# Order of the key and value projections of a context set in an eight-core Perceiver layer

## The chip, the cores and the metric

The program runs on the eight cores of one Trainium2 chip; each core computes the attention of all 16 batches for its own share of the output and exchanges nothing with the others. A core has five engines with a queue each: TensorE (PE, matmuls), VectorE (DVE), ScalarE (ACT), GpSimd (POOL) and SyncE (SP, which issues most DMAs). Every queue is worked off in program order, and engines wait for each other through semaphores. The metric is the device time of the slowest core, in microseconds (us).

## The reference, cut to what matters

```python
x = x + xattn(layernorm(x), ctx, ctx, mask, ...)   # the part that is changed
x = x + ssm(layernorm(x), ...)                     # a selective scan
x = x + guided_attention(layernorm(x), ...)

def xattn(query, key, value, mask, wq, bq, wk, bk, wv, bv, wo, bo):
    Q, K, V = proj(query, wq, bq), proj(key, wk, bk), proj(value, wv, bv)   # 16 heads of 16
    scores = einsum('bhqd,bhkd->bhqk', Q, K) / sqrt(16)
    scores = where(mask == 0, -1e9, scores)
    return einsum('bhqk,bhkd->bhqd', softmax(scores), V) @ wo + bo
```

x is (16, 64, 256), ctx (16, 1024, 256), the mask (16, 64, 1024). In these inputs only the last 256 keys of a batch can be unmasked, so the fast path projects and attends those alone; a flag made from the mask sends the program to a general path otherwise.

## The kernel before, in words

Four batches make a set, so a set has 4 x 256 = 1024 context columns, in two halves of 512. The keys and values of a set are eight units of projection: ("k", c, n) makes the keys of feature half c for context half n, six matmuls of 512 columns; ("v", j) makes the values of batch j of the set, twelve matmuls of 256 columns. Values 0 and 1 read the first context half, 2 and 3 the second. Each product is taken in three parts, from a high and a low part of the context (`ch`, `cl`) and of the weights. `KV_ORDER` (L67) is the order of the eight units; unit v is unit v % 8 of set v // 8.

The attention itself is worked in 32 groups, eight per set (feature half, then batch); two groups are a duo. The five engines each have a loop over the groups g, here called steps:

- TensorE (L1654): transposes of group g (L1585), on even g the scores of the next duo (L1569), the weighted sum of group g - 1 (L1599), on even g the turned inverses of duo g/2 - 1 (L1607), then unit g + 5 (`AHEAD`).
- ScalarE (L780): the high part of the keys of unit g + 4, if it is a key unit (`key_high`, L747), the exponentials of group g + 1 (`exp`, L754), the copies of the transposes of group g (`turned`, L762).
- VectorE (L1151): evacuation of unit g + 4 (`kv_evac`; of a key unit it is the low part, L1043, and waits for `key_high`; of a value unit a copy, L1048), the mask on the scores of group g + 2 (`masked`, L1060), on even g the three operations of `attended` (L1072 to L1078), and at some steps a cast of the next context half (`context_high`, L1003).
- GpSimd (L604), per duo d: on the first duo of a set the low part of the next set's first half (`context_low`, L536, waits for the cast) and, in sets 1 and 2, the mask of the next set (`mask_values`, L578), then `spread_inverse(d)` (L599), which the turned inverses of duo d on TensorE wait for. On the third duo it makes the low part of the second half.
- SyncE loads a context half again when its low part has been made.

All units but two share one PSUM bank, so a unit waits until the one before it has been evacuated (`wait(pe, kv_ready, v)` in `kv_unit`). The cast overwrites `ch`, so it waits until the last unit that reads the old half is through (`kv_mm` in `context_high`). Ahead of the loop stands a start-up in which units 0 to 4 alternate with layer norm and the queries.

Of the kernel before, what the change touches and what calls it, by code (L numbers as in the profile page):

```python
# [56 lines left out]
SETS = B // SB  # L57
PG = PAIRS // NC
GS = NC * SB
# [3 lines left out]
UNITS = 8  # L63
MC = ROWS // P


KV_ORDER = (("k", 0, 0), ("v", 0), ("k", 0, 1), ("v", 1), ("k", 1, 0), ("v", 2), ("k", 1, 1), ("v", 3))  # L67
AHEAD = 5


# [7 lines left out]
def build(nc, x, ctxT, ctx_tail, mask, mask_head, mask_tail, wq, wk, wv, wo, bo, winT, wxT, a_log, woutT, wqkv, wproj, bproj,  # L78
          vecs, consts, out):
    stack = ExitStack()  # L80
    with stack:
# [224 lines left out]
        ch_ready, cl_ready = sem("ch_ready"), sem("cl_ready")  # L306
# [7 lines left out]
        kv_mm, kv_ready = sem("kv_mm"), sem("kv_ready")  # L314
# [43 lines left out]
        def wait(eng, s, value):  # L358

            if value > 0:  # L360
                eng.wait_ge(s, value)
# [13 lines left out]
        def keys_step(s, c, n):  # L375

            return UNITS * s + KV_ORDER.index(("k", c, n)) + 1

# [336 lines left out]
        def _(act):  # L715
# [23 lines left out]
            def key_high(v):  # L739

                s, r = v // UNITS, v % UNITS
                if KV_ORDER[r][0] == "v":
                    return
                _, c, n = KV_ORDER[r]
                act.wait_ge(kv_mm, v + 1)
                wait(act, s_mm, GS // 2 * (s - 1))
                act.activation(KH[s % 2][:, c, HALF * n:HALF * n + HALF], unit_bank(v), ACT.Identity,  # L747
                               bias=vec[:, V_BK + c:V_BK + c + 1]).then_inc(kh_ready, 1)
# [26 lines left out]
            ln_evac(0, 3)  # L775
            exp(0)
            queries(1)
            key_high(2)
            key_high(4)
            for g in range(GROUPS):  # L780

                if g == HINT_AT:
# [159 lines left out]
        def _(dve):  # L942
# [55 lines left out]
            dve.tensor_scalar(bq_n[:, :], vec[:, V_BQ:V_BQ + NC], -SCALE, None, ALU.mult).then_inc(eps_ready, 1)  # L998
            def context_high(s, h):

                wait(dve, kv_mm, UNITS * (s - 1) + (5, 8)[h] if s > 0 else 0)
                dve.wait_ge(ctx_in[h], 16 * (s + 1))
                dve.tensor_copy(ch[h][:, :, :], ctx_t[h]).then_inc(ch_ready, 1)  # L1003

# [18 lines left out]
            def pair_queries(c):  # L1023

                dve.wait_ge(q_ready, c + 1)
                q = QF[:, c, 0:SB * S].rearrange("p (b q) -> p b q", b=SB)
                high, low = ([t[:, c, 0:SB, a, :] for a in range(2)] for t in (QPH, QPL))
                for a in range(2):
                    dve.tensor_scalar(high[a], q, par_of[:, a:a + 1], None, ALU.mult).then_inc(qp_first, 1)
                for a in range(2):  # L1030
                    dve.wait_ge(qp_first, 4 * c + a + 1)
                    dve.scalar_tensor_tensor(low[a], q, par_of[:, a:a + 1], high[a].bitcast(F32), ALU.mult, ALU.subtract
                                             ).then_inc(qp_first, 1)

            def kv_evac(v):

                s, r = v // UNITS, v % UNITS
                ps = unit_bank(v)
                if KV_ORDER[r][0] == "k":
                    _, c, n = KV_ORDER[r]  # L1040
                    cols = slice(HALF * n, HALF * n + HALF)
                    dve.wait_ge(kh_ready, 4 * s + NC * c + n + 1)
                    dve.scalar_tensor_tensor(KL[s % 2][:, c, cols], ps, vec[:, V_BK + c:V_BK + c + 1],  # L1043
                                             KH[s % 2][:, c, cols].bitcast(F32), ALU.add, ALU.subtract).then_inc(kv_ready, 1)
                else:
                    j = TK * KV_ORDER[r][1]
                    dve.wait_ge(kv_mm, v + 1)
                    dve.tensor_copy(V[s % 2][:, j:j + TK, :].rearrange("p k d -> p (k d)"), ps).then_inc(kv_ready, 1)  # L1048

            def masked(g):  # L1050

                s, c, j = group(g)
                dve.wait_ge(s_mm, g // 2 + 1)
                if g % GS == 0:
                    dve.wait_ge(msk_ready, s + 1)

                wait(dve, t_mm, 2 * (g - 1))
                dve.memset(gate[:, g % 2:g % 2 + 1], 0.0).then_inc(gate_step, 1)
                for k in range(PG):
                    dve.tensor_tensor_reduce(SM[g % 2][:, k, :], ps_s[k][:, TAIL * (g % 2):TAIL * (g % 2) + TAIL],  # L1060
                                             msk_b[s % 2][:, TAIL * j:TAIL * j + TAIL], 1.0, 3.0e38, ALU.add, ALU.min,
                                             least(g, k)).then_inc(sm_ready, 1)
# [80 lines left out]
            masked(0)  # L1143
            kv_evac(1)
            masked(1)
            pair_queries(1)
            kv_evac(2)
            kv_evac(3)
            kv_evac(4)
            context_high(1, 0)  # L1150
            for g in range(GROUPS + 1):  # L1151
                s, i = g // GS, g % GS

                if 0 < g and g - 1 + AHEAD < SETS * UNITS:
                    kv_evac(g - 1 + AHEAD)
                if g % 2 == 1:
                    inverse_sums(g // 2)
                if g == FLAG_AT:
                    write_flag()
                if g + 2 < GROUPS:  # L1160
                    masked(g + 2)
                if g >= 2 and g % 2 == 0:
                    attended(g // 2 - 1)

                if i == GS - 1 and s + 2 < SETS:
                    context_high(s + 2, 0)
                if i == 3 and s + 1 < SETS:
                    context_high(s + 1, 1)
                if g == 1:
                    mask_values(1)  # L1170
                if g in HEAD_AT:
                    join_head(HEAD_AT.index(g))
                if g == FLAG_AT - 3:
                    raise_flag()
                if 0 <= g - WO_AT < SETS - 1:
                    add_attention(g - WO_AT)
                    x1_stats(g - WO_AT)
                if g == HINT_AT:
                    ahead = dve.mark_branch_hint_location()
                if g == GROUPS - 1:  # L1180
                    general = load_flag(dve)
                if g == GROUPS:
                    add_last(NT - 2)
# [308 lines left out]
        def _(pe):  # L1492
# [41 lines left out]

            def kv_unit(v):
                s, r = v // UNITS, v % UNITS
                if r in (0, 2):

                    pe.wait_ge(cl_ready, 2 * s + r // 2 + 1)

                wait(pe, kv_ready, v - 1 if v < AHEAD else v)
                if KV_ORDER[r][0] == "k":
                    _, c, n = KV_ORDER[r]
                    u = NC * c + n
                else:
                    c, n, u = None, None, 4 + KV_ORDER[r][1]
                project_kv(u, c, n, unit_bank(v), (wkh, wkl, wvh, wvl), (ch, cl), kv_mm)
# [99 lines left out]
            kv_unit(1)  # L1647
            scores(0)
            ln_transposes(0, XN, (2, 3))
            queries(1)  # L1650
            kv_unit(2)
            kv_unit(3)
            kv_unit(4)
            for g in range(GROUPS + 1):  # L1654
# [382 lines left out]
```

## Time and profile before

| | us |
|---|---|
| median of 3 runs (lowest to highest) | 254.03 (236.14 to 254.41) |
| profiled execution | 236.28 |
| its span, slowest core (all cores 230.7 to 234.5) | 234.5 |
| TensorE busy | 217.9 (93%) |
| VectorE busy | 185.6 (79%) |
| ScalarE busy | 158.5 (68%) |
| GpSimd busy | 101.1 (43%) |
| chain that ended last: PE, DVE, ACT | 73%, 11%, 6% |

The profile is of one execution on its slowest core. The chain that ended last is followed back from the last instruction, at each step to what released it. A busy share is a mean over the whole span; the loop over the groups lies between about 31 and 146 us. The granted clock is TensorE's, as a share of full speed.

### The profile page before, as it was taken

To read this page: it belongs to the slowest core of one execution; us is meant where nothing else is said; L and a number is where in the kernel's file an instruction comes from. 1 tells how busy PE (TensorE), PEld (TensorE's weight loads), DVE (VectorE), ACT (ScalarE), POOL (GpSimd) and SP (SyncE) were. 2 spreads that over 40 slices of the span, in tenths; PEclk is the share of its full clock that TensorE was granted. 3 is DMA by queue.
4 is the path that set the end of the run, shared out by engine and by line. 5 is a ranking of instruction groups with operands and counts; after the bars stand their busy time and mean duration, and the time that the engine had idled before them with its cause. 6 is when DMAs were issued, how large, how long until landed. Compare 5 with 4: busy or idle time off the path is not lost.

```text
span 234.5 us, 5762 instructions; the slowest of 8 cores (230.7 to 234.5 us)
## 1 busy us (share of the span) xinstructions
PE 217.9 (93%) x2092; PEld 171.2 (73%) x2092; DVE 185.6 (79%) x624; ACT 158.5 (68%) x432; POOL 101.1 (43%) x147
## 2 busy tenths in 40 slices
PE   0498999999999999999999999699999999999995
PEld 0346687888878888878888787488666888776863
DVE  1779768988888998999989796859965799854933
ACT  2317669889888898888998984358966612475220
POOL 0002229979898647987824311500025250080210
PEclk9999999999999999999999999979999999999997
DMA  5999942026020282201200000300000000000000
GB/s 141 239 268 241 316 111 92 0 92 213 18 90 1 92 224 71 70 8 62 68 3 4 1 3 3 134 7 0 0 3 0 0 0 4 0 0 3 0 3 22
DMA packets 8015, 15.29 MB, mean 65 GB/s; under 512 B 1456, under 2 KB 4912, under 8 KB 7984
## 3 DMA queue, kind: packets, MB, share of 16 engines
q1 hardware_dynamic: 7552, 14.62, 21.3%
q10 hardware_dynamic: 432, 0.27, 0.6%
q8 instruction: 18, 0.29, 0.5%
q14 instruction: 13, 0.11, 0.1%
HBM read 14.75 MB, written 0.13 MB: 63 GB/s over the span
## 4 chain that ended last, share of the span: by engine, by line
PE 73%; DVE 11%; ACT 6%; DMA 5%; issue 2%; SPq 1%; DVEq 0%; ACTq 0%
PE psT L1585 11%; PE psOK L1524 10%; PE psOK L1532 8%; PE psOK L1599 7%; PE psS L1569 6%; DMA X<-x 5%; PE psS L1784 5%; PE psT L1930 4%; PE psOK L1784 4%; PE psT L1784 2%; PE psOK L1607 2%; PE psOK L1620 2%; PE psS L1807 2%; DVE arena L1338 2%; DVE arena L961 2%
## 5 line engine op out<-in xcount | busy, mean ns | idle before, releaser
L754 ACT ACTIVATE arena<-arena 128x256 f32<-128x256 f32 x112 | 55.5, 501 | 0.7 <-DVE arena L1060 0.7
L1060 DVE CUSTOM_DVE_ANT_0 arena<-psS,arena 128x256 f32<-128x256 f32 x128 | 46.5, 418 | 4.0 <-issue 4.0
L536 POOL TENSOR_TENSOR cl<-arena,ch 128x256 fp32r<-128x256 f32 x28 | 21.4, 794 | 35.7 <-DVE ch L1003 35.7
L762 ACT COPY arena<-psT 128x512 f32<-128x512 f32 x64 | 33.7, 578 | 2.2 <-PE psT L1585 2.1
L1585 PE MATMUL psT<-cst,arena 128*128 128x128 f32 x256 | 33.3, 273 | 0.5 <-ACT arena L762 0.5
L1585 PEld LDWEIGHTS psT<-cst,arena 128*128 128x128 f32 x256 | 29.2, 140 | 3.1 <-ACT arena L762 0.8
L599 POOL TENSOR_TENSOR arena<-arena,cst 128x256 f32<-128x256 f32 x16 | 10.3, 645 | 28.4 <-DVE arena L1066 28.3
L754 ACT ACTIVATION_READ_ACCUMULATOR arena<-arena 128x1 f32 x112 | 21.6, 193 | 0.0
L1599 PE MATMUL psOK<-arena 128*32 128x128 f32 x512 | 20.6, 279 | 0.0
L1532 PE MATMUL psOK<-wvh,ch 128*128 128x256 f32 x64 | 19.3, 301 | 0.0
L747 ACT ACTIVATE KH<-psOK,vec 128x512 fp32r<-128x512 f32 x16 | 11.0, 688 | 11.5 <-PE psOK L1524 11.5
L1532 PE MATMUL psOK<-wvh,cl 128*128 128x256 f32 x64 | 18.1, 283 | 0.0
L1532 PE MATMUL psOK<-wvl,ch 128*128 128x256 f32 x64 | 18.1, 283 | 0.0
L1306 DVE SCALAR_TENSOR_TENSOR arena<-arena,vec 128x1024 f32<-128x1024 f32 (+1 forms) x15 | 15.7, 1070 | 2.8 <-ACT arena L847 2.5
L1043 DVE SCALAR_TENSOR_TENSOR KL<-psOK,vec,KH 128x512 fp32r<-128x512 f32 x16 | 12.0, 748 | 7.0 <-ACT KH L747 6.6
L1599 PEld LDWEIGHTS psOK<-arena 128*32 128x32 f32 x512 | 12.0, 109 | 5.0 <-issue 3.2
L1524 PE MATMUL psOK<-ch,wkh 128*128 128x512 f32 x32 | 14.8, 463 | 0.2
L718 ACT ACTIVATE std<-mv,eps_c 128x1 f32<-128x1 f32 x16 | 4.2, 290 | 16.0 <-DVE mv L953 15.8
L1501 PE MATMUL psT<-cst,arena 128*128 128x128 f32 x32 | 5.5, 316 | 9.9 <-DVE arena L961 9.9
L949 DVE BATCH_NORM_STATS2 stat<-X 128x6 f32<-128x256 f32 x24 | 9.6, 417 | 5.2 <-DMA X<-x 4.8
L1524 PE MATMUL psOK<-ch,wkl 128*128 128x512 f32 x32 | 12.6, 394 | 0.0
L1524 PE MATMUL psOK<-cl,wkh 128*128 128x512 f32 x32 | 12.6, 392 | 0.0
(248 smaller groups left out, 554.9 us busy)
## 6 DMA issues: line engine op xcount, KB each, us to landing
arena<-ctx_tail SPq DMA_DIRECT2D x8, 512.0 KB, 4.5
win_then_head<-mask_head SPq DMA_DIRECT2D x8, 384.0 KB, 3.4
arena<-mask_tail SPq DMA_DIRECT2D x8, 256.0 KB, 7.2
X<-x SPq DMA_DIRECT2D x4, 256.0 KB, 8.3
win_then_head<-winT SPq DMA_DIRECT2D x1, 1024.0 KB, 14.8
arena<-wqkv SPq DMA_DIRECT2D x1, 768.0 KB, 5.0
late_weights<-woutT SPq DMA_DIRECT2D x1, 512.0 KB, 16.9
arena<-wq SPq DMA_DIRECT2D x1, 256.0 KB, 6.5
```

The lines of the kernel that those rows point to most:

```text
L536: low_part = pool.tensor_tensor(cl[h][:, c, cols], ctx_t[h][:, c, cols], ch[h][:, c, cols].bitcast(F32), ALU.subtract)
L754: act.activation(SM[g % 2][:, k, :], SM[g % 2][:, k, :], ACT.Exp, bias=least(g, k), scale=-1.0, accum_out=sums[:, g % 4, k:k + 1]).then_in ...
L762: act.copy(PT[g % 2][:, 2 * h:2 * h + 2].rearrange("p k t q -> p (k t q)"), psT[h][:, :]).then_inc(pt_ready, 1)
L1043: dve.scalar_tensor_tensor(KL[s % 2][:, c, cols], ps, vec[:, V_BK + c:V_BK + c + 1], KH[s % 2][:, c, cols].bitcast(F32), ALU.add, ALU.subt ...
L1060: dve.tensor_tensor_reduce(SM[g % 2][:, k, :], ps_s[k][:, TAIL * (g % 2):TAIL * (g % 2) + TAIL], msk_b[s % 2][:, TAIL * j:TAIL * j + TAIL] ...
L1306: dve.scalar_tensor_tensor(cv, XCP[:, c, rows, k:k + S], w, cv, ALU.mult, ALU.add).then_inc(conv_step, 1)
L1524: mm = pe.matmul(ps, w, x_, start=(k == 0), stop=(k == len(ops) - 1))
L1532: mm = pe.matmul(ps[:, D * j:D * j + D], x_, w, start=(k == 0), stop=(k == len(ops) - 1))
L1569: mm = pe.matmul(ps_s[g][:, TAIL * b:TAIL * b + TAIL], q[rows, c, SB * s + j, :, :].rearrange("p a q -> p (a q)"), keys[s % 2][rows, c, TA ...
L1585: mm = pe.transpose(psT[h][:, col:col + P], SM[g % 2][:, k, P * t:P * t + P], ident)
L1599: mm = pe.matmul(ps_pv[g % 2][32 * k:32 * k + 32, :], V[s % 2][:, TK * j + t, 32 * pair:32 * pair + 32], PT[g % 2][:, k, t, :], start=(t = ...
L1784: mm = pe.matmul(ps, weights[w][:, k, cols], (XNH, XNL)[x_][:, k, rows], start=(j == 0), stop=(j == len(high_low) - 1))
```

## The change

`KV_ORDER` is changed from k00 v0 k01 v1 k10 v2 k11 v3 to k00 v0 v1 k01 v2 k10 v3 k11. The last reader of the first context half, k10, thereby moves from fifth to sixth place, and the cast that overwrites the half from the end of the last step of a set (`i == GS - 1`) to the end of the first step of the next (`i == 0`). In the start-up the third unit, now a value unit, stands ahead of the second half of the queries. No instruction is added or taken away.

```diff
@@ -64,7 +64,7 @@
 MC = ROWS // P
 
 
-KV_ORDER = (("k", 0, 0), ("v", 0), ("k", 0, 1), ("v", 1), ("k", 1, 0), ("v", 2), ("k", 1, 1), ("v", 3))
+KV_ORDER = (("k", 0, 0), ("v", 0), ("v", 1), ("k", 0, 1), ("v", 2), ("k", 1, 0), ("v", 3), ("k", 1, 1))
 AHEAD = 5
 
 
@@ -775,8 +775,7 @@
             ln_evac(0, 3)
             exp(0)
             queries(1)
-            key_high(2)
-            key_high(4)
+            key_high(3)
             for g in range(GROUPS):
 
                 if g == HINT_AT:
@@ -998,7 +997,7 @@
             dve.tensor_scalar(bq_n[:, :], vec[:, V_BQ:V_BQ + NC], -SCALE, None, ALU.mult).then_inc(eps_ready, 1)
             def context_high(s, h):
 
-                wait(dve, kv_mm, UNITS * (s - 1) + (5, 8)[h] if s > 0 else 0)
+                wait(dve, kv_mm, UNITS * (s - 1) + (6, 8)[h] if s > 0 else 0)
                 dve.wait_ge(ctx_in[h], 16 * (s + 1))
                 dve.tensor_copy(ch[h][:, :, :], ctx_t[h]).then_inc(ch_ready, 1)
 
@@ -1143,11 +1142,10 @@
             masked(0)
             kv_evac(1)
             masked(1)
+            kv_evac(2)
             pair_queries(1)
-            kv_evac(2)
             kv_evac(3)
             kv_evac(4)
-            context_high(1, 0)
             for g in range(GROUPS + 1):
                 s, i = g // GS, g % GS
 
@@ -1162,8 +1160,8 @@
                 if g >= 2 and g % 2 == 0:
                     attended(g // 2 - 1)
 
-                if i == GS - 1 and s + 2 < SETS:
-                    context_high(s + 2, 0)
+                if i == 0 and s + 1 < SETS:
+                    context_high(s + 1, 0)
                 if i == 3 and s + 1 < SETS:
                     context_high(s + 1, 1)
                 if g == 1:
@@ -1534,9 +1532,9 @@
 
             def kv_unit(v):
                 s, r = v // UNITS, v % UNITS
-                if r in (0, 2):
-
-                    pe.wait_ge(cl_ready, 2 * s + r // 2 + 1)
+                if r in (0, 3):
+
+                    pe.wait_ge(cl_ready, 2 * s + r // 3 + 1)
 
                 wait(pe, kv_ready, v - 1 if v < AHEAD else v)
                 if KV_ORDER[r][0] == "k":
@@ -1647,8 +1645,8 @@
             kv_unit(1)
             scores(0)
             ln_transposes(0, XN, (2, 3))
+            kv_unit(2)
             queries(1)
-            kv_unit(2)
             kv_unit(3)
             kv_unit(4)
             for g in range(GROUPS + 1):
```

VectorE around step 8. Before, the cast of the next first half (CAST ch) stands ahead of step 8's evacuation (KL) and mask; the line numbers of the changed kernel are one or two lower.

```order
L1003 CAST ch<-arena 128x1024 [waits ctx_in0,kv_mm]
L1043 SCALAR_TENSOR_TENSOR KL<-psOK,vec,KH 128x512 [waits kh_ready]
L1058 MEMSET arena 128x1 [waits t_mm,s_mm]
...
L1072 COPY arena<-psOK 128x256 [waits r_mm]
L1074 TENSOR_TENSOR arena<-psOK,arena 128x256 [waits inv_copied]
L1078 SCALAR_TENSOR_TENSOR XNT<-arena,vec 128x128 [waits o_read]
L1048 COPY arena<-psOK 128x512 [waits kv_mm]
```

Now, at the same place of the program:

```order
L1047 COPY arena<-psOK 128x512 [waits kv_mm]
L1057 MEMSET arena 128x1 [waits t_mm,s_mm]
...
L1071 COPY arena<-psOK 128x256 [waits r_mm]
L1073 TENSOR_TENSOR arena<-psOK,arena 128x256 [waits inv_copied]
L1077 SCALAR_TENSOR_TENSOR XNT<-arena,vec 128x128 [waits o_read]
L1002 CAST ch<-arena 128x1024 [waits ctx_in0,kv_mm]
L1042 SCALAR_TENSOR_TENSOR KL<-psOK,vec,KH 128x512 [waits kh_ready]
```

The cast has gone behind the mask and the three operations of `attended` of step 8; the evacuation in step 8 is now a copy of values, that of step 9 one of keys.

TensorE in the start-up, before: transposes of the layer norm (L1501), queries (L1513), the third unit (k01).

```order
L1501 MATMUL psT<-cst,arena 128x128 [waits xnt_ready,xn_ready]
L1501 MATMUL psT<-cst,arena 128x128 x3
L1513 MATMUL psT<-XNT,arena 128x512 [waits xnt_ready,wq_in]
L1513 MATMUL psT<-XNT,arena 128x512 x3
L1524 MATMUL psOK<-ch,wkh 128x512 [waits kv_ready,cl_ready]
```

Now:

```order
L1499 MATMUL psT<-cst,arena 128x128 [waits xnt_ready,xn_ready]
L1499 MATMUL psT<-cst,arena 128x128 x3
L1530 MATMUL psOK<-wvh,ch 128x256 [waits kv_ready]
...
L1511 MATMUL psT<-XNT,arena 128x512 [waits xnt_ready,wq_in]
L1511 MATMUL psT<-XNT,arena 128x512 x3
L1522 MATMUL psOK<-ch,wkh 128x512 [waits kv_ready,cl_ready]
```

A value unit of twelve matmuls stands ahead of the queries, and the key unit of the second half comes behind them as the fourth.

TensorE in step 2 and the start of step 3, before: weighted sum, turned inverses, a value unit.

```order
L1599 MATMUL psOK<-arena 32x128 [waits kv_ready,pt_ready]
L1599 MATMUL psOK<-arena 32x128 x7
L1607 MATMUL psOK<-cst,arena 128x128 [waits rl_ready]
L1607 MATMUL psOK<-cst,arena 128x128
L1532 MATMUL psOK<-wvh,ch 128x256 [waits kv_ready]
...
L1585 MATMUL psT<-cst,arena 128x128 [waits p_ready,pt_ready]
```

Now:

```order
L1597 MATMUL psOK<-arena 32x128 [waits kv_ready,pt_ready]
L1597 MATMUL psOK<-arena 32x128 x7
L1605 MATMUL psOK<-cst,arena 128x128 [waits rl_ready]
L1605 MATMUL psOK<-cst,arena 128x128
L1522 MATMUL psOK<-ch,wkh 128x512 [waits kv_ready]
...
L1583 MATMUL psT<-cst,arena 128x128 [waits p_ready,pt_ready]
```

The unit of this even step is now one of keys; three of the four key units of a set stand in even steps, where before all four stood in odd ones.

## Rows read from the trace of the kernel before

**Rows 1.** Chain of waits in order of time, core 7: start us, us, engine, tile, line, count.

```profile
59.67 0.88 PE psT L1585 x8
...
62.03 0.37 PE psOK L1607 x2
...
63.84 0.87 PE psT L1585 x8
64.71 0.57 PE psOK L1599 x16
...
69.23 0.37 PE psOK L1607 x2
...
88.47 0.88 PE psT L1585 x8
...
98.06 0.44 PE psOK L1607 x2
```

**Rows 2.** Timeline of GpSimd (POOL), core 7: start us, us, engine, line, operation.

```profile
60.48 2.83 POOL L536 TENSOR_TENSOR cl<-arena,ch 128x256 fp32r<-128x256 f32 x4 [1.03 <-DVE ch L1003]
63.40 4.77 POOL L578 TENSOR_SCALAR arena<-arena 128x256 f32<-128x256 int32 x4
68.24 0.62 POOL L599 TENSOR_TENSOR arena<-arena,cst 128x256 f32<-128x256 f32 x1
...
89.28 3.48 POOL L536 TENSOR_TENSOR cl<-arena,ch 128x256 fp32r<-128x256 f32 x4 [2.13 <-DVE ch L1003]
...
97.39 0.62 POOL L599 TENSOR_TENSOR arena<-arena,cst 128x256 f32<-128x256 f32 x1
```

**Rows 3.** Waits, 45 to 125 us: us in total, times, longest.

```profile
PEld psOK L1607 <- POOL arena L599: 0.3, 1, 0.3
```

**Rows 4.** Timeline of VectorE (DVE), steps 7 to 9.

```profile
59.71 0.69 DVE L1003 CAST ch<-arena 128x1024 fp32r<-128x1024 f32 x1 [0.47 <-PE psOK L1524]
...
63.80 0.35 DVE L1078 SCALAR_TENSOR_TENSOR XNT<-arena,vec 128x128 f32<-128x128 f32 x1
64.07 0.68 DVE L1048 COPY arena<-psOK 128x512 f32<-128x512 f32 x1
```

**Rows 5.** Timeline of TensorE (PE), start-up.

```profile
23.26 3.67 PE L1513 MATMUL psT<-XNT,arena 128*128 128x512 f32 x8 [0.82 <-ACT XNT L723]
...
27.93 0.39 PE L1524 MATMUL psOK<-cl,wkh 128*128 128x512 f32 x1
...
29.89 0.50 PE L1524 MATMUL psOK<-ch,wkh 128*128 128x512 f32 x1
```

**Rows 6.** Timeline of ScalarE (ACT), steps 26 and 27.

```profile
124.69 0.69 ACT L747 ACTIVATE KH<-psOK,vec 128x512 fp32r<-128x512 f32 x1 [0.67 <-PE psOK L1524]
125.27 0.50 ACT L754 ACTIVATE arena<-arena,mask_ok 128x256 f32<-128x256 f32 x1
...
127.24 1.05 ACT L762 COPY arena<-psT 128x512 f32<-128x512 f32 x2
...
130.17 1.05 ACT L762 COPY arena<-psT 128x512 f32<-128x512 f32 x2
```

**Rows 7.** Timeline of TensorE, the transposes of step 28.

```profile
130.79 1.14 PE L1585 MATMUL psT<-cst,arena 128*128 128x128 f32 x8 [0.53 <-ACT arena L762]
```

**Rows 8.** Windows, core 7: length, busy us (count) by engine, then granted clock.

```profile
60.00:90.00 30.00, 30.00 (x397) 25.11 (x395) 26.74 (x107) 27.32 (x89) 21.48 (x29) 1.00 0.28 82
146.00:152.40 6.40, 4.11 (x26) 3.02 (x26) 5.61 (x17) 2.29 (x4) 3.35 (x15) 1.00 0.36 124
152.40:157.00 4.60, 4.52 (x17) 3.69 (x18) 3.19 (x8) 1.94 (x4) 0.13 (x2) 0.63 0.03 9
```

**Rows 9.** Windows, core 6, the same stretch.

```profile
146.00:152.40 6.40, 4.71 (x34) 3.73 (x34) 5.70 (x18) 3.53 (x6) 3.49 (x16) 1.00 0.40 127
```

**Rows 10.** Timeline of TensorE, 24 matmuls of L1784: core 7, then core 6.

```profile
153.90 6.79 PE L1784 MATMUL psS<-q_low,win_parts 128*128 128x512 f32 x24
...
151.93 5.71 PE L1784 MATMUL psS<-q_low,win_parts 128*128 128x512 f32 x24
```

## The prediction, as it was put on record

> **What bounds the kernel now.** I read the page's chain of waits first, then the same chain in order of time, then the queues of the three engines that hand work to TensorE, and last the granted clock. Below, T is the eight transposes of a group, S the scores of the next pair of groups, W the weighted sum, R the two turned inverses, and K and V are one key or value unit. A step is one turn of TensorE's loop: an even one is T S W R and a unit, an odd one T W and a unit. T(8) is the T of step 8, R(4) the R of duo 4 (in step 10).
>
> From the first steps up to step 26 the chain never leaves TensorE: each piece starts where the one ahead ends, and from one R to the next, two steps later, it is 69.23 - 62.03 = 7.20 us, and the four pairs of a set take 88.47 - 59.67 = 28.80 [rows 1]. So a change in this stretch can only gain where TensorE stands still, which is in the start-up, and it loses wherever it makes TensorE wait. The view to read for that is GpSimd's queue. In set 1 it takes the low part of the context (60.48), the four mask pieces (63.40) and the spread of the inverses (68.24 to 68.86) one behind the other, and the first began the moment VectorE's cast was through (the bracket, 1.03 us of waiting for L1003) [rows 2]. R(4) starts at 69.23 [rows 1], 0.37 us behind that spread. In set 2 the same three run from 89.28 to 98.01 [rows 2] and R(8) starts at 98.06 [rows 1]: here TensorE already waited for GpSimd, and the list of waits has it as 0.3 us, once [rows 3]. This chain has no slack left.
>
> **The change part by part.** No instruction is added or removed; units, one cast per set and the key evacuations change place.
>
> *The cast moved from step 7 to step 8.* Before, the cast of the next set's first half starts at 59.71, 0.04 us behind the start of T(8) at 59.67 [rows 4, 1]. It stood behind the fourth unit of the set's half, done in step 7. That last reader is now the sixth unit, in step 8, and in VectorE's program the cast stands behind that step's mask and the three operations of `attended`. In the trace those are through at 64.07, where the next copy starts [rows 4]: 4.40 us after T(8). The key unit of step 8 ends about 4.2 us after T(8) (63.84 - 59.67 [rows 1]), so that wait ends first. The cast therefore starts 4.40 us after T(8).
> GpSimd begins 60.48 - 59.71 = 0.77 us behind the cast's start, and needs 68.24 + 0.62 - 60.48 = 8.38 us up to the end of the spread in set 1, 97.39 + 0.62 - 89.28 = 8.73 us in set 2 [rows 2, 4]. R can start at 4.40 + 0.77 + 8.38 + 0.05 = 13.60 us after T(8), and 13.95 us after T(16). Before it started 69.23 - 59.67 = 9.56 and 98.06 - 88.47 = 9.59 us after them [rows 1]. So R(4) and R(8) come 4.04 and 4.36 us later: **+8.4 us**. Behind R on TensorE's queue stand the unit of that step and everything after it, so nothing else fills the time. GpSimd's own queue is not changed; what it delays after the spread (the pairing of queries, and the next context load on SyncE's queue) is wanted several steps later. In set 0 VectorE turns the mask, not GpSimd, and in set 3 there is no next set: two stalls, not four. The two chains are each other's bounds: 8.38 in both takes 0.35 us off, 8.73 in both adds as much.
>
> *Key units in even steps.* Three of the four key units of a set now stand in even steps, so their evacuation (ScalarE, then VectorE) falls in an odd step, where TensorE has only T and W, 0.87 + 0.57 = 1.44 us [rows 1], ahead of the next unit in the same bank. In the start-up the same path is seen alone: a key unit ends at 27.93 + 0.39 = 28.32 and the next user of the bank starts at 29.89 [rows 5], 1.57 us. That is 0.13 us of waiting. ScalarE adds to it: its key evacuation goes ahead of the exponentials and the two copies, 125.27 - 124.69 = 0.58, 127.24 - 125.27 = 1.97 and 1.05 us [rows 6], so the second copy is through about 3.64 us after the key unit. A T that had to wait for that copy ended 131.93 - 131.22 = 0.71 us after it [rows 6, 7], which puts T's end 4.35 us after the key unit, against 2.88 + 0.87 = 3.75 without a wait. Bounds per place are 0.13 and 0.6 us; I take the middle, 0.35. Places: steps 0, 2, 6, 10, 14, 18, 22 and 24 (those of steps 8 and 16 vanish in the stalls above): **+2.8 us**.
>
> *The start-up.* A value unit goes ahead of the second half of the queries, into a hole of 0.82 us in which TensorE waits for ScalarE's copy [rows 5]; the hole is filled, and the key unit that waited for its bank (29.89, where 28.32 + 63.84 - 62.40 = 29.76 would do) no longer does. **-1.0 us.** The second half's keys come one unit later, and the loop's second scores then wait for nothing new.
>
> *The end of the units.* The last unit was a value, and is now the key of step 26. Before, ScalarE's key evacuation at 124.69 led to the T of step 28 at 130.79, 6.1 us [rows 6, 7]. Now the key unit ends some 4.2 us after T(26), and behind it come 0.04 + 0.58 + 1.97 + 0.58 + 0.04 = 3.2 us of ScalarE up to the first copy: 7.4 us. **+1.2 us.**
>
> Sum: 8.4 + 2.8 - 1.0 + 1.2 = +11.4 us.
>
> *TensorE's clock.* In the dense loop the granted clock is 1.00. After TensorE had been busy for only 4.11 of 6.40 us, it was 0.63 on average over the next 4.6 us of core 7 [rows 8]. On core 6, busy 4.71 us in that stretch [rows 9], the same 24 matmuls behind it took 5.71 us, against 6.79 on core 7 [rows 10]. A fall there to the lower level costs between 1.1 us (those matmuls) and 0.37 x 4.6 = 1.7 us. The new stalls leave TensorE idle for some 4 us in one piece, more than anything in that stretch, so I expect a fall behind each, at 1.4 us: **+2.8 us** more.
> The Trainium skill, "TensorE: Matmul & The Clock Gate", Part 1, says that "the default state is throttled, and activity releases the throttle"; by that rule the sum is +14.2 us, and where it did not bite here it would stay at +11.4. The trace agrees that a less busy TensorE fell below its upper level of 2.4 GHz (the 0.63 is a mean over that level and the lower one, 1.2 GHz); how 4 us of idle inside the loop is taken no row shows.
>
> All this is against the profiled execution: 236.28 us for a span of 234.5. It agrees with the lowest of the runs shown (236.14); their median is 254.03. Forecast: 236.3 + 14.2 = **250.5 us**.
>
> **The rivals.**
> 1. *The stalls come, the clock holds.* For it: no row of before shows a fall inside the loop, and 0.53 us of idle ahead of step 28's T is the longest there [rows 7]. Against it: rows 8. Time 236.3 + 11.4 = 247.7 us.
> 2. *Not slower: GpSimd's chain stays hidden.* Place: the spread ahead of R(4) and R(8). It would need the cast to R path to give 8.4 us of cover, where TensorE now has 9.56 - 4.40 - 0.77 = 4.4 us. It decides at about 0.9 us per stall: below that the sum stays under 2%. Without stalls and falls the price is 2.8 - 1.0 + 1.2 = +3.0 us, 239.3 us. Nothing in the rows shortens the chain by half.
> 3. *Only the start-up gain shows*: the queues absorb the key waits too, 235.3 us. Against it: the 1.57 us path does not fit into 1.44.
> 4. *ScalarE becomes the bound of the odd steps*: all eight waits at 0.6 us and both chains at 8.73, 250.5 + 2.0 + 0.4 = 252.9, and up to 255 if a clock fall is added elsewhere.
>
> That the change does not do what it says is excluded by the instruction order.
>
> **How the numbers follow.** Chances: forecast 0.50, rival 1 0.30, rival 4 0.09, rival 2 0.08, rival 3 0.03. About 2% (4.7 us) is what a measurement of this kernel can tell from no change. Slower by more: 0.50 + 0.30 + 0.09 = 0.89. Within: rival 2 and a third of rival 3, 0.09. Faster: the other 0.02, for rival 3 with a fall of the clock less at the end of the kernel. The low end is rival 1 with the shorter chain twice and key waits at 0.13: 236.3 + 11.4 - 0.35 - 1.8 = 245.5; with an end of the units that costs nothing and a start-up gain doubled it is 243. The likeliest cases alone lie in 246 to 254. The high end is not one of them: if the median of the changed kernel's runs stands as high above its profile as it does here, 254.0 + 11.4 = 265.4, so the range reaches to 266.
>
> **What would show it.** R of steps 10 and 18 starting 13 to 14 us after T of steps 8 and 16, with the wait put down to GpSimd's spread, some 4 us each; cast and first subtraction 4.4 us later against T(8); the granted clock below 1.00 behind both; 7.4 to 7.6 us per pair of steps elsewhere in place of 7.20; the hole ahead of the second queries gone; the T of step 28 about 7.4 us after that of step 26. I am wrong if GpSimd's masks are not between cast and spread, if the cast starts ahead of `attended`, or if the two R wait less than 2 us.

## The result, and the profile after

The changed kernel took **251.14 us** (median of 4 runs, 250.4 to 251.75), **1.061 of the time before** (95% interval 1.056 to 1.066): slower. Runs in which the cores of one die ran at a lower clock than the other die's, or which lie over 1.5% above the fastest of their kernel (254.41 and 254.03 of the four of before are such), are left out of the ratios; where a group of experiments has few or no others, the medians of the spans of cores 4 to 7 are compared.

Line numbers of the profile after are one or two lower: the transposes T are L1583, the turned inverses R are L1605. First the list of waits of core 7 from 45 to 145 us (engine, tile and line that waited, what it waited for: us in total, times, longest):

```profile
ACT KH L747 <- PE psOK L1522: 23.4, 10, 6.6
...
PEld psOK L1605 <- POOL arena L599: 9.0, 3, 4.3
PE psOK L1605 <- POOL arena L599: 8.1, 2, 4.1
...
PEld psOK L1530 <- DVE KL L1042: 2.6, 6, 0.5
```

PEld is TensorE's load of weights, PE the matmul behind it. The wait of R's load for GpSimd's spread, 0.3 us and once in [rows 3], is 9.0 us in three; two of them, 8.1 us, hold up the matmuls as well: two stalls of 4 us each. The last line is new: a value unit waits for the evacuation of the key unit ahead of it. The timeline of GpSimd, core 7, around both stalls (start us, us, engine, line, operation; in brackets the idle time before and its releaser):

```profile
66.07 3.54 POOL L536 TENSOR_TENSOR cl<-arena,ch 128x256 fp32r<-128x256 f32 x4 [5.82 <-DVE ch L1002]
69.70 4.48 POOL L578 TENSOR_SCALAR arena<-arena 128x256 f32<-128x256 int32 x4
74.26 0.61 POOL L599 TENSOR_TENSOR arena<-arena,cst 128x256 f32<-128x256 f32 x1
...
101.67 3.54 POOL L536 TENSOR_TENSOR cl<-arena,ch 128x256 fp32r<-128x256 f32 x4 [6.34 <-DVE ch L1002]
105.30 4.46 POOL L578 TENSOR_SCALAR arena<-arena 128x256 f32<-128x256 int32 x4
109.83 0.61 POOL L599 TENSOR_TENSOR arena<-arena,cst 128x256 f32<-128x256 f32 x1
```

It is the chain of [rows 2], in the same order. What is new is the bracket: GpSimd stood idle for 5.82 and 6.34 us until VectorE's cast came, where it was 1.03 and 2.13. The cast itself, in VectorE's timeline:

```profile
65.03 0.35 DVE L1077 SCALAR_TENSOR_TENSOR XNT<-arena,vec 128x128 f32<-128x128 f32 x1
65.30 0.69 DVE L1002 CAST ch<-arena 128x1024 fp32r<-128x1024 f32 x1
```

And TensorE's timeline, from T(8) to behind the stall:

```profile
60.64 1.14 PE L1583 MATMUL psT<-cst,arena 128*128 128x128 f32 x8
...
66.70 0.39 PE L1530 MATMUL psOK<-wvh,ch 128*128 128x256 f32 x1 [0.25 <-DVE KL L1042]
...
70.21 0.64 PE L1597 MATMUL psOK<-arena 128*32 128x128 f32 x16
74.93 0.69 PE L1605 MATMUL psOK<-cst,arena 128*128 128x128 f32 x2 [4.08 <-POOL arena L599]
75.27 0.78 PE L1522 MATMUL psOK<-ch,wkh 128*128 128x512 f32 x1
75.84 0.63 PE L1522 MATMUL psOK<-ch,wkl 128*128 128x512 f32 x1
```

For comparison, the same timeline of before, core 7:

```profile
59.51 1.03 PE L1585 MATMUL psT<-cst,arena 128*128 128x128 f32 x8
...
69.16 0.44 PE L1607 MATMUL psOK<-cst,arena 128*128 128x128 f32 x2
```

The cast starts 65.30 - 60.64 = 4.66 us after T(8), where it was 59.71 - 59.51 = 0.20 [rows 4]. R(4) starts 74.93 - 60.64 = 14.29 us after T(8), where it was 9.65. Behind it the key matmuls take 0.63 us, where one takes 0.39 in [rows 5]: the granted clock has fallen. The windows of core 7 say the same (stretch, length, busy us and count by engine, granted clock, DMA share, GB/s):

```profile
70.00:74.00 4.00, 0.85 (x28) 0.45 (x20) 1.46 (x9) 1.60 (x6) 3.81 (x4) 1.00 0.45 134
74.00:78.00 4.00, 3.07 (x9) 2.39 (x10) 1.20 (x3) 0.00 (x0) 3.92 (x7) 0.59 0.00 1
...
108.00:112.00 4.00, 1.50 (x5) 1.31 (x6) 0.74 (x2) 0.00 (x0) 3.86 (x6) 0.61 0.00 0
112.00:116.00 4.00, 4.00 (x29) 3.04 (x27) 1.73 (x8) 2.21 (x8) 2.78 (x5) 0.54 0.00 0
```

TensorE is busy for 0.85 of 4 us (the first number behind the length), and then runs at 0.59 of full speed, a mean over 1.2 and 2.4 GHz. All eight cores show it behind both stalls. The share of the chain of waits that lies on TensorE fell from 73% to 54%, and GpSimd, which was not in it, has 10%.

Where the time went, as the mean over the eight cores of the starts of T (and R) in TensorE's timeline, profile after less profile before, beside the terms of the prediction:

| stretch | predicted | measured |
|---|---|---|
| start to T(0) | -1.0 | -0.53 |
| T(0) to T(8) | +1.05 | +1.17 |
| T(8) to R(4) | +4.04 | +4.65 |
| R(4) to T(16) | +2.1 | +2.16 |
| T(16) to R(8) | +4.36 | +4.52 |
| R(8) to T(24) | +2.1 | +2.30 |
| T(24) to T(26) | +0.35 | +0.39 |
| T(26) to T(28) | +1.2 | +1.28 |
| T(28) to T(31) | 0 | +0.54 |
| T(31) to the end | 0 | -0.75 |
| sum | +14.2 | +15.7 |

The steps of the loop make a second table, which all experiments below are read by: the time from one T to the next, us, one core each. It is worked out from the starts of T and repeats to a few hundredths from core to core and between the groups of runs, except where the clock falls.

| kernel | step 8 | 9 | 10 | 11 | 12 | 13 | 14 | 15 |
|---|---|---|---|---|---|---|---|---|
| before | 4.17 | 3.03 | 4.17 | 3.03 | 4.16 | 3.04 | 4.16 | 3.04 |
| changed | 4.22 | 3.39 | 9.65 | 3.38 | 4.27 | 3.07 | 4.11 | 3.37 |
| masks behind | 4.21 | 3.39 | 4.19 | 3.38 | 4.26 | 3.08 | 4.11 | 3.38 |
| cast late alone | 4.17 | 3.22 | 9.84 | 4.28 | 4.16 | 3.04 | 4.16 | 3.04 |
| one key unit even | 4.11 | 3.38 | 4.25 | 3.18 | 4.17 | 4.46 | 4.17 | 3.08 |
| masks behind, key evacuation twice | 4.21 | 3.95 | 4.20 | 3.95 | 4.27 | 3.08 | 4.10 | 3.94 |

### The profile page after: what moved, and what is told of

Its sections match the earlier page's. It is cut to its first block, busy times and chain, and to the rows that moved or that the text cites. A ratio compares the mean times of both kernels' runs of the same rounds, so it can differ in the third digit from the quotient of the medians.

```text
span 249.9 us, 5762 instructions; the slowest of 8 cores (247.0 to 249.9 us)
## 1 busy us (share of the span) xinstructions
PE 221.9 (89%) x2092; PEld 172.9 (69%) x2092; DVE 185.0 (74%) x624; ACT 159.0 (64%) x432; POOL 102.3 (41%) x147
## 4 chain that ended last, share of the span: by engine, by line
PE 54%; DVE 13%; POOL 10%; issue 8%; ACT 7%; DMA 5%; SPq 2%; POOLq 0%; DVEq 0%; ACTq 0%
PE psOK L1522 7%; PE psT L1583 6%; PE psOK L1530 6%; DMA X<-x 5%; PE psS L1567 4%; PE psS L1782 4%; PE psOK L1597 3%; PE psOK L1782 3%; POOL arena L578 3%; POOL cl L536 3%; PE psT L1928 3%; PE psT L1782 2%; PE psOK L1618 2%; PE psS L1805 2%; PE psOK L1605 2%
## 5 line engine op out<-in xcount | busy, mean ns | idle before, releaser
L536 POOL TENSOR_TENSOR cl<-arena,ch 128x256 fp32r<-128x256 f32 x28 | 22.2, 824 | 47.4 <-DVE ch L1002 47.4
L1583 PE MATMUL psT<-cst,arena 128*128 128x128 f32 x256 | 35.1, 281 | 1.8 <-ACT arena L762 1.8
L1583 PEld LDWEIGHTS psT<-cst,arena 128*128 128x128 f32 x256 | 29.7, 144 | 6.5 <-ACT arena L762 3.6
L1304 DVE SCALAR_TENSOR_TENSOR arena<-arena,vec 128x1024 f32<-128x1024 f32 (+1 forms) x15 | 15.7, 1071 | 1.5 <-ACT arena L846 1.1
L1522 PE MATMUL psOK<-ch,wkh 128*128 128x512 f32 x32 | 15.6, 488 | 0.4 <-DVE KL L1042 0.4
L1605 PE MATMUL psOK<-cst,arena 128*128 128x128 f32 x32 | 7.5, 319 | 8.2 <-POOL arena L599 8.1
L1530 PEld LDWEIGHTS psOK<-wvh,ch 128*128 128x128 f32 x64 | 12.1, 189 | 3.6 <-DVE KL L1042 3.0
L718 ACT ACTIVATE std<-mv,eps_c 128x1 f32<-128x1 f32 x16 | 4.4, 294 | 15.7 <-DVE mv L952 15.4
L1499 PE MATMUL psT<-cst,arena 128*128 128x128 f32 x32 | 6.2, 348 | 8.6 <-DVE arena L960 8.6
L1071 DVE COPY arena<-psOK 128x256 f32<-128x256 f32 x16 | 6.7, 421 | 9.3 <-PE psOK L1605 9.3
## 6 DMA issues: line engine op xcount, KB each, us to landing
late_weights<-woutT SPq DMA_DIRECT2D x1, 512.0 KB, 15.7
```

Source lines behind the costliest of these rows:

```text
L536: low_part = pool.tensor_tensor(cl[h][:, c, cols], ctx_t[h][:, c, cols], ch[h][:, c, cols].bitcast(F32), ALU.subtract)
L1304: dve.scalar_tensor_tensor(cv, XCP[:, c, rows, k:k + S], w, cv, ALU.mult, ALU.add).then_inc(conv_step, 1)
L1522: mm = pe.matmul(ps, w, x_, start=(k == 0), stop=(k == len(ops) - 1))
L1530: mm = pe.matmul(ps[:, D * j:D * j + D], x_, w, start=(k == 0), stop=(k == len(ops) - 1))
L1583: mm = pe.transpose(psT[h][:, col:col + P], SM[g % 2][:, k, P * t:P * t + P], ident)
L1605: mm = pe.transpose(ps_inv[b], rl[d % 2][:, b, :], ident)
```

## The experiments

**1. Take the masks out of GpSimd's chain.**

```diff
-                    if i == 0 and s > 0:
-                        mask_values(s + 1)
 ...
                 spread_inverse(d)
+                if i == 1 and 0 < s < SETS - 1:
+                    mask_values(s + 1)
```

> The changed kernel, with GpSimd's mask products of the second half moved from ahead of the turned-inverse products' spread to behind the spread of the set's second duo. Theory (the two stalls of TensorE are GpSimd's queue: cast, low halves, masks, spread): what is left ahead of R(4) and R(8) is about 4.7 us to the cast, 3.5 us of low halves and 0.6 us of spread, so R(4) starts about 9.7 to 10.2 us after T(8), where it was 14.29 after the change and 9.65 before; the granted clock stays at 1.00 through 60 to 120 us; and some 2 x 4.3 us of stall and 2 x 1.4 us of clock come back: about 240 us, 1.015 of the time before. Rival (the late cast by itself, or the new places of the key units, is the cost): R(4) at or above 12 us after T(8), or the steps longer elsewhere, and at least 245 us.

(The mask products are those of the next set.) Measured: 243.11 us, **1.015** of before (1.010 to 1.020), from 1.061. GpSimd's timeline, core 7, with the spread now right behind the low halves:

```profile
64.94 3.55 POOL L536 TENSOR_TENSOR cl<-arena,ch 128x256 fp32r<-128x256 f32 x4 [5.80 <-DVE ch L1002]
68.45 0.62 POOL L599 TENSOR_TENSOR arena<-arena,cst 128x256 f32<-128x256 f32 x1
...
73.88 4.86 POOL L578 TENSOR_SCALAR arena<-arena 128x256 f32<-128x256 int32 x4
```

The cast is as late as in the changed kernel (the bracket, 5.80), but R(4) starts 10.14 us after T(8) in the mean of the cores, and step 10 is 4.19 us. The granted clock is 1.00 in all windows from 60 to 120 us. So both stalls and both falls of the clock need the masks between cast and spread. What is left, 243.11 - 239.14 = 3.97 us, is not GpSimd's: from 30 to 146 us the list of waits of core 7 has TensorE waiting for it once, for 0.3 us.

**2. The late cast alone, in the old order.**

```diff
-            context_high(1, 0)
             for g in range(GROUPS + 1):
 ...
-                if i == GS - 1 and s + 2 < SETS:
-                    context_high(s + 2, 0)
+                if i == 0 and s + 1 < SETS:
+                    context_high(s + 1, 0)
```

> The kernel before with its order of units, in which only VectorE's cast of the next set's first context half is issued where the change has it, in the set's own first step instead of the last step of the set ahead. Theory (the queue of GpSimd behind the late cast is the whole of the stalls): R(4) and R(8) stall as in the changed kernel, about 9.2 us together, with the clock falling behind each for another 2.7 us, so about 248 us, 1.05 of the time before; only the key units' share and the end are missing. Rival (the order of the units is the cost, the cast is not): 236 to 238 us, within 1% of before.

Measured: 253.85 us, **1.060** (1.052 to 1.068), more than expected. TensorE's timeline of core 7:

```profile
68.73 0.65 PE L1598 MATMUL psOK<-arena 128*32 128x128 f32 x16
73.64 0.69 PE L1606 MATMUL psOK<-cst,arena 128*128 128x128 f32 x2 [4.27 <-POOL arena L599]
73.98 0.56 PE L1531 MATMUL psOK<-wvh,ch 128*128 128x256 f32 x1
74.34 0.41 PE L1531 MATMUL psOK<-wvl,ch 128*128 128x256 f32 x1
```

The stall is there without any key unit having moved: R(4) 14.18 us after T(8), R(8) 14.16 after T(16). The rival falls. The ratio is 0.010 above the one expected, about 2.4 us (in this group before took 239.14 us). The falls of the clock cost more (T(8) to T(24) is 12.6 us longer than before, of which 8.9 are stalls, so 3.7, not 2.7). In set 0 the R of step 4 waits too, which was not expected: step 4 is 4.81 us instead of 4.17, with 0.6 us of waiting for GpSimd's spread; in the changed kernel that step is 4.37. And the work behind T(31), the same in all kernels, took 93.7 us here, 92.3 to 92.7 in the profiles of experiments 1, 3 and 4 of the same group; why is not shown.

**3. Keep TensorE busy in the stalls.**

```diff
+                if g in (10, 18):
+                    for _ in range(34):
+                        pe.transpose(ps_inv[0], ident, ident)
                 if g >= 2 and g % 2 == 0:
                     turn_inverse(g // 2 - 1)
```

> The changed kernel with 34 transposes of the identity added on TensorE ahead of R(4) and of R(8), which nobody reads: dummy work that lies in the stall and ends before GpSimd is done. Theory (each stall costs its own length and, as a second charge, the granted clock of the work behind it, because TensorE stood idle): the stalls stay, R(4) again about 14.3 us after T(8), but the clock holds 1.00 behind them, T(8) to T(16) falls from about 35.6 to about 34.2 us, and the time is about 248.4 us, 2.7 us less than the changed kernel, 1.05 of before. Rival (the clock falls for another reason, or the work behind a stall is not bound by TensorE's clock): no difference, about 251 us.

Measured: **1.051** (1.046 to 1.056), and T(8) to T(16) and T(16) to T(24) 34.17 and 34.16 us in the mean, where the changed kernel had 35.61 and 35.80 in its first profile. The intervals of the two ratios touch, so the two kernels were run once more on one chip:

> The changed kernel once more, on one chip with the next one. Theory: 1.061 to 1.065 of the time before, T(8) to T(16) 35.4 to 36.3 us with the granted clock below 1.00 behind both stalls. Rival (the first ratio came from its chip): outside 1.055 to 1.070.

> The kernel with the 34 dummy transposes in each of the two stalls again, beside the changed kernel on one chip. Theory (the clock behind the stalls costs 1.5 us each, and only TensorE's idleness makes it fall): T(8) to T(16) and T(16) to T(24) 34.15 us each with R(4) still 14.3 us after T(8), and the time 1.0 to 1.3% below the changed kernel's on the same chip. Rival (the work behind the stall hides the clock, what was seen to T(31) is given back later): the same time as the changed kernel within 0.4%.

Measured by the spans of cores 4 to 7: before 234.1, changed 250.6 (1.070), with the dummies 247.25 (1.056): **3.35 us, 1.3%, less** for 68 more transposes. (1.070 is above the 1.061 to 1.065 expected and at the edge of that rival's bounds; experiment 5 comes back to it. T(8) to T(16) was 35.97 us in the mean of the cores, as expected, and with the dummies 34.17.) TensorE's timeline with them, core 5:

```profile
69.31 0.65 PE L1597 MATMUL psOK<-arena 128*32 128x128 f32 x16
69.88 3.93 PE L1665 MATMUL psOK<-cst 128*128 128x128 f32 x34
74.04 0.44 PE L1605 MATMUL psOK<-cst,arena 128*128 128x128 f32 x2 [0.22 <-POOL arena L599]
...
74.54 0.40 PE L1522 MATMUL psOK<-ch,wkl 128*128 128x512 f32 x1
```

R comes no sooner (14.30 us after T(8) on these cores, 14.29 without the dummies), but the matmuls behind it take 0.40 us instead of 0.63, and the window from 74 to 78 us shows a granted clock of 1.00, against 0.57 on the same core of the changed kernel. The stall therefore has two prices: its length, about 4.6 us, and 1.7 us of slower clock behind it, of which the second goes where TensorE has something to do meanwhile. The Trainium skill, "TensorE: Matmul & The Clock Gate", Part 1, has it that activity is what releases the throttle; the trace agrees, with those 0.57 and 1.00.

**4. The start-up alone.** Only the first set has the changed order, up to its fourth unit.

```diff
+FIRST_ORDER = (("k", 0, 0), ("v", 0), ("v", 1), ("k", 0, 1), ("k", 1, 0), ("v", 2), ("k", 1, 1), ("v", 3))
 ...
             ln_transposes(0, XN, (2, 3))
-            queries(1)
             kv_unit(2)
+            queries(1)
```

> The kernel before, with the changed order in the first set alone, and there only up to its fourth unit: first key unit, both value units of the first half, then the second key unit and on as before; the second of the value units ahead of the queries. Sets 2 and 3, the place of the casts and of the masks are those of before. Theory (the start-up part of the change is a gain by itself, a unit put into a hole of TensorE's, and the 1.41 us from S(0) to T(0) is real): about 235 us, 0.994 of before, S(0) to T(0) 9.5 us instead of 10.9. Rival (something else sets the first turn and the unit just moves the hole): no difference, within 0.3% of before, T(0) to T(2) longer by what S(0) to T(0) is shorter.

Measured in 5 rounds: 237.36 us, **0.995** of before (0.991 to 0.998). TensorE's timeline of core 7:

```profile
19.64 0.39 PE L1574 MATMUL psS<-KH,q_high 32*128 32x256 f32 x4 [0.23 <-DVE KL L1048]
...
22.93 3.60 PE L1518 MATMUL psT<-XNT,arena 128*128 128x512 f32 x8
29.17 1.22 PE L1590 MATMUL psT<-cst,arena 128*128 128x128 f32 x8
```

The bracket of 0.82 us ahead of the second queries [rows 5] is gone; S(0) to T(0) is 29.17 - 19.64 = 9.53 us, where before it is 10.95 to 10.97 on all cores. T(8) to T(24) is what it was before (28.80 and 28.99 us). But in this profile much of the gain goes again behind T(0): on core 7 the first four steps take 15.57 us at a granted clock of 0.82, where before they take 13.73 at 1.00, and in the mean of the cores T(0) to T(2) is 0.6 us longer, which is half of what the rival said. Whether the order brings this clock is not shown; kernels with the old start-up show it as well (0.83 on cores 0 and 1 in experiment 5). Over all runs the theory's 0.994 holds: this part of the change is a small net gain, and this kernel is the fastest of the three.

**5. One key unit in an even step, instead of three.** Masks behind as in experiment 1, and

```diff
-KV_ORDER = (("k", 0, 0), ("v", 0), ("v", 1), ("k", 0, 1), ("v", 2), ("k", 1, 0), ("v", 3), ("k", 1, 1))
+KV_ORDER = (("k", 0, 0), ("v", 0), ("k", 0, 1), ("v", 1), ("v", 2), ("k", 1, 0), ("k", 1, 1), ("v", 3))
```

This run, the next two and one more of the changed kernel shared a chip:

> The changed kernel once more, beside the others of this group on one chip. Theory (the difference is a property of the program: 9.2 us of stalls, about 3 us of clock behind them, about 4.5 us of the units' new places, less the start-up gain): 1.060 of the time before, as in the first comparison. Rival (the chip of the first comparison made part of it): a ratio outside 1.055 to 1.066.

> The changed kernel with the mask products behind, as in the first experiment, and with another order of the units: k00 v0 k01 v1 v2 k10 k11 v3, so that one key unit of a set instead of three is issued in an even step of TensorE's loop, the last unit of all is a value unit again, and the cast is as late as in the changed kernel. Theory (a key unit in an even step costs about 0.4 us, from the 1.2 us that the first experiment's set took longer with three of them, and the end 1.3 us): T(8) to T(16) about 29.2 us instead of 30.0, three places in all, no cost at the end, no start-up gain either: about 1.2 us over the kernel before, 1.005. Rival (what the first experiment left is the cost of the late cast and of GpSimd's order): as there, 1.015, with T(8) to T(16) at 30.0 us.

The changed kernel was at 249.55 against 233.45 us in the spans of cores 4 to 7, **1.069**. That is outside the bounds set for it, but no sign of the chip, as the bounds came from another measure: by spans of cores 4 to 7 the first comparison gives 248.55 (its four runs) against 233.1 us (the one profile of before), 1.066, beside the 1.070 of experiment 3. The stalls repeat: from T(8) to T(24) the mean of these cores took 71.3 us in the first profile and 71.7 in this one. T(0) to T(8) went from 29.28 to 29.65 us, at a granted clock of 0.96 or 0.97 in the first four steps instead of 1.00; what lowered it stays open.

The new order came to 239.0 us, **1.024**: neither theory. The table of steps shows why. Step 9, behind the only key unit in an even step, is 3.38 us, and steps 11 and 15, which were 3.38 with key units ahead, are 3.18 and 3.08: the price moved with the key units, as said. But step 13 became 4.46 us. TensorE's timeline of core 7 there:

```profile
78.98 1.03 PE L1583 MATMUL psT<-cst,arena 128*128 128x128 f32 x8
...
81.94 0.50 PE L1522 MATMUL psOK<-ch,wkh 128*128 128x512 f32 x1 [1.35 <-POOL cl L536]
```

This order wants the second half's low part one step earlier than the changed one does, and GpSimd makes it behind the masks that I had moved there. In steps 13 and 21 that costs 1.4 and 1.6 to 1.8 us (2.7 on one core), and in set 0 the R of step 4 waits as in experiment 2 (4.7 us, on six cores). The order was no clean test of the sum, but is one of the step.

**6. and 7. Who makes the step behind a key unit longer?** In both, ScalarE's evacuation of the key units in the loop is done twice. Both expectations say ten units; in the traces it is 14 in the new order, eleven of them in even steps, and 13 in the old order, all in odd ones:

```diff
+                if v >= AHEAD:
+                    act.activation(KL[s % 2][:, c, HALF * n:HALF * n + HALF], unit_bank(v), ACT.Identity,
+                                   bias=vec[:, V_BK + c:V_BK + c + 1])
                 act.activation(KH[s % 2][:, c, HALF * n:HALF * n + HALF], unit_bank(v), ACT.Identity,
```

> The first experiment's kernel (changed order, mask products behind) with ScalarE's evacuation of a key unit done twice inside the loop: an extra pass of the same size, whose result is overwritten, ahead of the real one: some 0.6 to 0.7 us more of ScalarE for each of ten units. Theory (a key unit in an even step is paid for by ScalarE, whose evacuation stands at the head of the line ahead of the copies that the same step waits for): the eight units in even steps cost their 0.6 us more each, the two in odd steps little: about 5 us more than the first experiment, 1.035 of the time before, T(8) to T(16) about 31.8 us instead of 30.0. Rival (the wait is for a bank of TensorE's or for VectorE, and ScalarE has time to spare): within 1 us of the first experiment, 1.015.

> The kernel before with the same doubled evacuation of ten key units by ScalarE (an extra pass whose result is overwritten). Theory (in the old order every key unit is issued in an odd step, ahead of which ScalarE stands idle for about 0.7 us): the extra passes fall into that idle time, 1.000 to 1.008 of the time before, T(8) to T(16) at most 0.5 us longer than 28.8. Rival (ScalarE's work counts wherever it stands): about 10 x 0.6 us more, 1.025.

Measured in the spans of cores 4 to 7: in the new order 245.5 us, **1.052**, in the old order 233.7 us, **1.001**. With the old order T(8) to T(16) is 28.80 us to the hundredth, as before; only step 27 grew, by 0.58. In the new order every step that was 3.38 us is 3.95, 0.57 more, which is one evacuation (66.56 - 65.99 below), and steps 5 and 13 behind a value unit (3.08 us) are unchanged. The time grew more than the 5 us expected: eleven steps grew, not eight, step 21 is 0.27 us longer, and the clock falls behind the T of step 28 on five of the eight cores (step 28 is 6.1 to 6.2 us there instead of 4.68), where in the first experiment it did on three. ScalarE's timeline of the new order, core 4:

```profile
65.41 0.69 ACT L748 ACTIVATE KL<-psOK,vec 128x512 fp32r<-128x512 f32 x1 [1.05 <-PE psOK L1525]
65.99 0.68 ACT L750 ACTIVATE KH<-psOK,vec 128x512 fp32r<-128x512 f32 x1
66.56 0.51 ACT L757 ACTIVATE arena<-arena,mask_ok 128x256 f32<-128x256 f32 x1
```

and TensorE's:

```profile
66.17 0.64 PE L1600 MATMUL psOK<-arena 128*32 128x128 f32 x16
67.51 0.39 PE L1533 MATMUL psOK<-wvh,ch 128*128 128x256 f32 x1 [0.69 <-DVE KL L1045]
```

The bracket, 0.25 us in the changed kernel, is 0.69: the next unit waits for the bank, which ScalarE and then VectorE must read. Behind a key unit of an even step TensorE has only T and W ahead of the next unit, too little to cover the evacuation; behind one of an odd step it has T, S, W and R, which in experiment 7 covered even a doubled one.

## Why the prediction was right or wrong

**The step that failed is the last one, from the sum to the forecast: its base.** The sum was put on the one profiled execution, 236.28 us, while the median shown, 254.03, was left standing as the time before; the high end of 266 came from carrying its distance over. Beside that median, 250.5 us reads as 1.4% faster, while the chances said slower. The runs show that 254 is not the kernel's usual time: of the 37 runs of before on record 35 lie between 236.1 and 242.7 us, and only two of the first four at 254. Against 236.28 the forecast was a ratio of 1.060, and 1.061 was measured. That the time itself came so close, 250.5 for 251.14, is in part luck: from profile to profile the kernel lost 15.7 us, not 14.2, and the terms miss by up to 0.8.

**The stalls: the mechanism was right, the size 0.8 us short** (9.2 for 8.4). Part of this is a reading. The chain of [rows 1] counts T(8) from the end of the piece ahead, 59.67; by the timeline it starts at 59.51. So the way to the cast was 4.56 us and not 4.40, and R(4) stood 9.65 us behind T(8), not 9.56. The cast came at 4.66: T(8) itself took 1.14 instead of 1.03 us in the new order and the mask waited for it. And in set 1 the chain was 8.80 us, not 8.38, because the subtractions took 3.54 us, as they had (3.48) in set 2 of before, and not the 2.83 of set 1 [rows 2]; why stands in the last section. Experiments 1 and 2 show that the late cast and the masks are both needed, and are enough.

**The clock: the step was right, its term a little small.** 1.4 us behind each stall was taken from the range of 1.1 to 1.7. It was 1.4 and 1.6 in the first profile, against the loop with dummies, and 1.7 and 1.7 in the pair of experiment 3 (cores 4 to 7). Rival 1 (the clock holds) is refuted by the granted clock, and experiment 3 shows what the same stalls cost without the fall. A third place was missed, the T of step 28, here on core 7:

```profile
147.49 1.14 PE L1583 MATMUL psT<-cst,arena 128*128 128x128 f32 x8 [1.77 <-ACT arena L762]
```

All eight cores wait there for 1.76 or 1.77 us (before 0.53 [rows 7]); on cores 0, 4 and 6 the clock fell behind it, to 0.72 in the mean of step 28, on the others it stayed at 1.00. Those three cores make the +0.54 of T(28) to T(31).

**Key units in even steps: right in size and cause.** The middle of the bounds, 0.35 us, is the measured 3.38 - 3.03. Of the two mechanisms named, the wait for the bank is the one the trace shows, 0.25 us of it in the bracket of step 9. Experiment 6 shows that ScalarE's evacuation is on the way to it: 0.57 us more there make the step 0.57 us longer. VectorE's part, which follows, was not changed by any run. Rival 4 (ScalarE binds the odd steps at 0.6 us each) overstated it.

**The end of the units: right** (1.2 against 1.28), by the same path: 1.77 - 0.53 = 1.24 us more of waiting ahead of the T of step 28.

**The start-up: the order gains more, the kernel less.** S(0) to T(0) fell by 1.4 us on seven cores (10.95 to 9.53), not by 1.0, but T(0) came only 0.53 us earlier in the mean: S(0) itself starts at times that differ by over a microsecond between cores and runs (0.7 us later here), and on core 7 the clock was low (0.57 from 20 to 24 us) just there. Experiment 4, with 12 runs, has it at 0.5%, 1.3 us, for the whole kernel. The -0.75 behind T(31) belongs to no term; nothing was changed there. Rival 3 expected this gain alone, and rival 2 no stalls; both are excluded by the list of waits.

## What to carry to other kernels

An engine that is 43% busy can still be the one that a moved instruction runs into: look at which of its queued work stands between the moved release and the next consumer, and count that, not its share. A producer's order can be freed for less than the order of its consumer: here moving four mask products behind a later spread gave back some 4.5 of 6 per cent. A stall that stayed (experiment 3) could still be rid of its second price, the clock of the work behind it. And say first which runs are the kernel's time; a sum is only as good as the number it is put on.

## What the runs showed of the hardware

**GpSimd beside VectorE.** The four subtractions that make the low part are alike, but not equally long. GpSimd's timeline of the changed kernel, core 7, one by one, and then VectorE's pass over the mask's head:

```profile
66.76 0.74 POOL L536 TENSOR_TENSOR cl<-arena,ch 128x256 fp32r<-128x256 f32 x1
67.45 0.75 POOL L536 TENSOR_TENSOR cl<-arena,ch 128x256 fp32r<-128x256 f32 x1
68.15 1.46 POOL L536 TENSOR_TENSOR cl<-arena,ch 128x256 fp32r<-128x256 f32 x1
```

```profile
68.07 0.95 DVE L1112 CUSTOM_DVE_ANT_0 win_then_head<-win_then_head 128x768 f32<-128x768 int32 x1
```

The one that ran beside this pass took 1.46 us, the others 0.74 and 0.75; with the pass in set 2 of before the four took 3.48, without it in set 1 2.83 [rows 2]. The Trainium skill, "GPSIMD Engine Reference", Key points, says that GpSimd shares its SBUF interfaces with VectorE and that instructions of VectorE with two SBUF inputs contend; the pass reads two, and the trace agrees. No experiment took the pass away, so this rests on the timelines.

**The work behind the loop differs between groups of runs.** From T(31) to the end, which no kernel here changes, the mean of the cores was 91.13 us in the profile of before and 90.38 in that of the changed kernel, with a granted clock of 1.00 from 160 to 205 us on all cores. In experiments 1 to 4, which ran together on one chip, it was 92.3 to 93.7 us, with granted clocks down to 0.81 in that stretch in experiments 1 and 4. What lowers the clock there is not shown; kernels should be compared within a group that ran together.
